# Pair products of 40 embedding fields: split float32 on 128 rows, or plain float32 in the two row halves

**Profiler page.** How to read it: one execution, slowest core, us unless ns; L and a number is a source line. 1 busy time by engine, 2 the same in 40 slices (tenths; PEclk the granted TensorE clock), 3 DMA queues, 4 the chain that set the end, 5 groups by cost and what they waited for, 6 DMA issues and landing times.

```text
span 375.1 us, 5160 instructions
## 1 busy us (share of the span) xinstructions
PE 344.7 (92%) x1846; PEld 204.6 (55%) x1846; DVE 281.2 (75%) x281; ACT 168.1 (45%) x228; POOL 205.3 (55%) x177
## 2 busy tenths in 40 slices
PE   0445899999899999999999999999999999999997
PEld 0333545555455656566565665656556565564874
DVE  1565898878699798888897978979789788885010
ACT  1259986654554475528271814618227124010010
POOL 5788777878778887878885633832203105220000
PEclk9966999999999999999999999999999999999999
DMA  5551942151551665454656240480802501000000
GB/s 134 194 138 41 277 101 74 26 133 28 133 131 27 147 181 133 116 148 98 167 141 170 69 126 13 129 203 24 225 0 64 162 0 58 0 2 0 0 2 0
DMA packets 15077, 35.79 MB, mean 95 GB/s; under 512 B 4622, under 2 KB 4878, under 8 KB 15052
## 3 DMA queue, kind: packets, MB, share of 16 engines
q1 hardware_dynamic: 10316, 30.60, 30.1%
q0 software_dynamic: 4736, 4.86, 5.8%
HBM read 22.34 MB, written 0.00 MB: 60 GB/s over the span
## 4 chain that ended last, share of the span: by engine, by line
PE 70%; POOL 11%; DMA 6%; issue 5%; ACT 4%; DVE 2%; SPq 0%; DVEq 0%; POOLq 0%; ACTq 0%
PE psum L626 22%; PE psum L641 20%; PE psum L627 19%; POOL gathered L412 10%; DMA e_pairs<-in_tbl 5%; PE psum L675 2%; PE psum L667 2%; PE psum L668 2%; PE psum L669 2%; PE psum L597 1%; POOL lo L423 1%; DMA gathered<-in_tbl,ids_sb 1%; DVE prod L563 1%; DVE z_parts L525 1%; ACT e_hi L474 1%
## 5 line engine op out<-in xcount | busy, mean ns | idle before, releaser
L563 DVE TENSOR_TENSOR prod<-psum,e_pairs 128x1024 f32<-128x1024 f32 x200 | 232.3, 1217 | 31.4 <-PE psum L627 30.8
L412 POOL DMA_INDIRECT gathered<-in_tbl,ids_sb x148 | 145.0, 980 | 59.6 <-issue 40.8
L626 PE MATMUL psum<-e_hi,stack 128*128 128x512 f32 x400 | 165.4, 414 | 3.7 <-issue 3.6
L627 PE MATMUL psum<-e_lo,stack 128*128 128x512 f32 x400 | 157.6, 394 | 0.0
L626 PEld LDWEIGHTS psum<-e_hi,stack 128*128 128x128 f32 x400 | 75.5, 189 | 60.0 <-issue 32.9
L641 PE MATMUL psum<-prod,sel_sb 128*32 128x512 f32 x800 | 98.9, 600 | 1.0 <-DVE prod L563 1.0
L627 PEld LDWEIGHTS psum<-e_lo,stack 128*128 128x128 f32 x400 | 75.8, 189 | 13.9
L423 POOL TENSOR_TENSOR lo<-raw,hi 128x1024 fp32r<-128x1024 f32 x21 | 50.5, 2407 | 37.1 <-ACT hi L438 36.8
L474 ACT CAST e_hi<-psum 64x512 fp32r<-64x512 f32 x22 | 12.8, 581 | 91.8 <-PE psum L597 91.5
L444 ACT CAST stack<-raw 64x1024 fp32r<-64x1024 f32 x50 | 52.2, 1047 | 0.7
L641 PEld LDWEIGHTS psum<-prod,sel_sb 128*32 128x32 f32 x800 | 19.6, 109 | 47.2 <-issue 31.3
(11 more groups left out here) (37 smaller groups left out, 158.2 us busy)
## 6 DMA issues: line engine op xcount, KB each, us to landing
raw<-in_chunks SPq DMA_DIRECT2D x29, 512.0 KB, 5.6
stack<-lo SPq DMA_DIRECT2D x50, 256.0 KB, 4.0
gathered<-in_tbl,ids_sb POOLq DMA_INDIRECT x148, 3.7
e_pairs<-in_ids_row SPq DMA_DIRECT2D x3, 250.0 KB
e_pairs<-in_tbl SPq DMA_DIRECT2D x3, 250.0 KB
w_sb<-in_w SPq DMA_DIRECT2D x1, 512.0 KB
ids_sb<-in_idx SPq DMA_DIRECT2D x1, 80.0 KB, 2.0
ident_sb<-in_ident SPq DMA_DIRECT2D x1, 64.0 KB, 13.2
```

What stands on the lines that cost most here:

```text
L412: pool.indirect_dma_start(out=gathered[:, n % G_RING // 2, bt, n % 2, :], out_offset=None, in_=tables[ORDER[n]], in_offset=bass.IndirectOf ...
L563: nc.vector.tensor_tensor(prod[:, n % PROD_RING, :, :], psum[:, u:u + 2, :], e, ALU.mult)\
L626: nc.tensor.matmul(bank, weights, e_hi[:, k % K_RING, :], start=True, stop=False)
L627: last = nc.tensor.matmul(bank, weights, e_lo[:, k % K_RING, :], start=False, stop=True)
```

**Starting point.**

| what | value |
|---|---|
| median of 3 runs | 377.06 us (376.11 to 377.74) |
| span of the profiled execution | 375.1 us |
| PE busy | 344.7 us, 92% |
| DVE busy | 281.2 us, 75% |
| POOL busy | 205.3 us, 55% |
| ACT busy | 168.1 us, 45% |
| chain that ended last, by engine | PE 70%, POOL 11%, DMA 6%, issue 5%, ACT 4%, DVE 2% |
| HBM read | 22.34 MB |

**Task.**

```python
# BATCH 512, 40 fields, embedding width 64, 780 pairs (i < j), 16 dense features
e = jnp.stack([tbl_0[ids[:, 0]], ..., tbl_39[ids[:, 39]]], axis=1)      # 512 x 40 x 64, float32
p, q = e[:, rowidx], e[:, colidx]                                       # 512 x 780 x 64
z = jnp.einsum('bie,fie,bif->bi', p, param, q)                          # param: 64 x 780 x 64
h = jnp.concatenate([z, dense_ctx], axis=1)                             # 512 x 796
h = jnp.maximum(h @ W_top1 + b_top1, 0.0)                               # 796 x 512
h = jnp.maximum(h @ W_top2 + b_top2, 0.0)                               # 512 x 256
y = h @ W_top3                                                          # 256 x 1
```

**Change tried.** The weights and the embeddings are used as plain float32. Fields are taken in couples (2c, 2c+1), in their own order: both are gathered into one 128-column buffer, transposed together, and copied once by ScalarE to e_pairs, with the even field in rows 0 to 63 and the odd one in rows 64 to 127. A slot has one float32 matmul of 64 rows in each row half, one for each field of a couple. Splitting the weights and the embeddings, the one-hot fields and the moves between rows are gone; weights are loaded by DMA alone. Still 200 slots and 100 quads. The sums are issued in sessions of four quads, two slots behind, with twelve product buffers for six; the product banks in PSUM are three pairs from the start. The MLP is as it was, with its weights' split on ScalarE and GpSimd.

```diff
-TILES = []
-for _k in range(1, FIELDS):
-    _ms = list(range((_k + 1) // 2))
-    TILES += [(_k, m) for m in (_ms if _k % 2 else _ms[::-1])]
...
+COUPLES = FIELDS // 2
+SLOTS = []
+for _c in range(1, COUPLES):
+    SLOTS += [(_c, _c, m, m) for m in range(_c)]
+    if _c % 2:
+        SLOTS.append((_c - 1, _c, _c - 1, _c))
...
+NS = len(SLOTS)
+LAST_COUPLE = [max(s[:2]) for s in SLOTS]
...
-RAW_RING, HI_RING, LO_RING, STACK_RING = 3, 2, 2, 5
-G_RING, D_RING, K_RING = 6, 3, 4
-PROD_RING = 6
-ONEHOT_AHEAD, DOUBLED_AHEAD = 1, 1
...
+U_SLOTS = 3
+WEIGHT_RING, G_RING, PROD_RING = 4, 6, 12
+SESSION, BEHIND = 4, 2
+LEAD = 4
+W1_AT = 100
...
-SINGLE_QUADS = 20
-COUPLES = 18
...
+    steps = [("T", 0), ("T", 1)]
+    couples, quads = 2, 0
+    for s in range(NS):
+        if s == W1_AT:
+            steps += [("W", c) for c in range(W1_CHUNKS)]
+        lead = 1 if couples < 15 else LEAD
+        while couples < COUPLES and s + lead < NS and LAST_COUPLE[s + lead] >= couples:
+            steps.append(("T", couples))
+            couples += 1
+        steps.append(("M", s))
+        while quads + SESSION <= QUADS and s >= 2 * (quads + SESSION) - 1 + BEHIND:
+            steps += [("S", q) for q in range(quads, quads + SESSION)]
+            quads += SESSION
+    return steps + [("S", q) for q in range(quads, QUADS)]
...
+            for c in range(COUPLES):
+                if c >= G_RING:
+                    pool.wait_ge(transposed, c - G_RING + 1)
+                for k in (2 * c, 2 * c + 1):
                     for bt in range(BT):
                         pool.indirect_dma_start(
-                            out=gathered[:, n % G_RING // 2, bt, n % 2, :], out_offset=None, in_=tables[ORDER[n]],
-                            in_offset=bass.IndirectOffsetOnAxis(ap=ids_sb[:, bt, ORDER[n]:ORDER[n] + 1], axis=0))\
-                            .then_inc(field_in[n % G_RING], 16)
-                else:
-                    pool.wait_ge(hi_done, n + 1)
-                    if n < CHUNKS:
-                        moved_out(pool, n)
-                        lo_part, hi_part = lo[:, n % LO_RING, :], hi[:, n % HI_RING, :]
-                    else:
-                        lo_part, hi_part = stack[:, n % STACK_RING, 1, :], stack[:, n % STACK_RING, 0, :]
-                    nc.gpsimd.tensor_tensor(lo_part, raw[:, n % RAW_RING, :], hi_part.bitcast(f32), ALU.subtract)\
-                      .then_inc(lo_pool, 1)
+                            out=gathered[:, c % G_RING, bt, k % 2, :], out_offset=None, in_=tables[k],
+                            in_offset=bass.IndirectOffsetOnAxis(ap=ids_sb[:, bt, k:k + 1], axis=0))\
+                            .then_inc(couple_in[c % G_RING], 16)
+            for c in range(W1_CHUNKS):
+                pool.wait_ge(w1_hi_done, c + 1)
+                nc.gpsimd.tensor_tensor(w1_lo[:, c, :], w1_raw[:, c, :], w1_hi[:, c, :].bitcast(f32), ALU.subtract)\
+                  .then_inc(w1_lo_done, 1)
...
-            def hi_parts(c):
...
-            def stack_hi(c, half):
...
+                if what == "T":
                     act.wait_ge(transposed, n + 1)
+                    nc.scalar.copy(e_pairs[:, n, :], psum[:, E_BANK, :]).then_inc(e_done, 1)
...
+                if what == "M":
                     dve.wait_ge(u_done, n + 1)
-                    pairs_ready(dve, TILES[2 * n + 1][0])
+                    dve.wait_ge(e_done, LAST_COUPLE[n] + 1)
                     if n >= PROD_RING:
                         dve.wait_ge(reduced, (n - PROD_RING) // 2 + 1)
...
+            def transpose_couple(c):
+                if c == 0:
+                    pe.wait_ge(ident_in, 16)
+                else:
+                    pe.wait_ge(e_done, c)
+                pe.wait_ge(couple_in[c % G_RING], 16 * 2 * BT * (c // G_RING + 1))
+                for bt in range(BT):
+                    last = nc.tensor.transpose(psum[:, E_BANK, P * bt:P * (bt + 1)],
+                                               gathered[:, c % G_RING, bt, :, :].rearrange("p o e -> p (o e)"),
+                                               ident_sb[:])
+                last.then_inc(transposed, 1)
...
             def multiply_slot(s):
-                before = last_with(slot_bank, s, slot_bank(s))
-                if before is not None:
-                    pe.wait_ge(prod_done, before + 1)
-                elif slot_bank(s) == E_BANKS[1]:
-                    field_bank_read(pe, last_with(field_bank, FIELDS, E_BANKS[1]))
-                for t in (2 * s, 2 * s + 1):
-                    k = TILES[t][0]
-                    c, u = t // CHUNK, t % CHUNK // 2
-                    if t % CHUNK == 0:
-                        stacked(pe, c)
-                        pe.wait_ge(lo_in[c % STACK_RING], 32 * (c // STACK_RING + 1))
-                    if t == FIRST_TILE[k]:
-                        parts_ready(pe, k)
-                    weights = stack[:, c % STACK_RING, t % 2, P * u:P * (u + 1)]
-                    bank = psum[:, slot_bank(s) + place_in_slot(t), :]
-                    nc.tensor.matmul(bank, weights, e_hi[:, k % K_RING, :], start=True, stop=False)
-                    last = nc.tensor.matmul(bank, weights, e_lo[:, k % K_RING, :], start=False, stop=True)
+                c, at = s // CHUNK, P * (s % CHUNK)
+                if s % CHUNK == 0:
+                    pe.wait_ge(weights_in[c % WEIGHT_RING], 16 * (c // WEIGHT_RING + 1))
+                pe.wait_ge(e_done, LAST_COUPLE[s] + 1)
+                if s >= U_SLOTS:
+                    pe.wait_ge(prod_done, s - U_SLOTS + 1)
+                for o in range(2):
+                    rows = slice(EMB * o, EMB * (o + 1))
+                    last = nc.tensor.matmul(psum[:, slot_bank(s) + o, :], weights[rows, c % WEIGHT_RING, at:at + P],
+                                            e_pairs[rows, SLOTS[s][o], :], start=True, stop=True)
                 last.then_inc(u_done, 1)
             def reduce_quad(q):
...
                 for g in range(4):
-                    t = 4 * q + g
                     last = nc.tensor.matmul(psum[32 * g:32 * g + 32, Z_BANK, :], sel_sb[:, 30 - 2 * w:62 - 2 * w],
-                                            prod[:, (t // 2) % PROD_RING, place_in_slot(t), :],
+                                            prod[:, (2 * q + g // 2) % PROD_RING, g % 2, :],
                                             start=(w == 0), stop=(w == last_window and (g > 0 or q < QUADS - 1)),
                                             skip_group_check=True)
                 last.then_inc(reduced, 1)
...
```

More of the change, by code:

```diff
@@ L37 @@
 PAIRS = FIELDS * (FIELDS - 1) // 2
[L41 to L60, removed]
-TILES = []
-for _k in range(1, FIELDS):
-    _ms = list(range((_k + 1) // 2))
-    TILES += [(_k, m) for m in (_ms if _k % 2 else _ms[::-1])]
[L68 to L71, removed]
+COUPLES = FIELDS // 2
[5 more added lines that the diff above has]
+NS = len(SLOTS)
+NT = 2 * NS
 QUADS = NT // 4
-CHUNK = 16
-CHUNKS = NT // CHUNK
+LAST_COUPLE = [max(s[:2]) for s in SLOTS]
+CHUNK = 8
+CHUNKS = NS // CHUNK
 ZT = 64
@@ L77, with tile @@
 W1_CHUNKS = -(-ZB // 2)
-ALL_CHUNKS = CHUNKS + W1_CHUNKS
 Z_WINDOWS = ZT // 4
 DENSE_ROW = 2 * ((NT % ZT) // 4)
-SMALL_AT = [k for k in range(FIELDS) if is_small(k)]
-GATHERED_AT = [k for k in range(FIELDS) if not is_small(k)]
 def pair_index(i, j):
     return i * (2 * FIELDS - i - 1) // 2 + j - i - 1
+def tile(t):
+    s = SLOTS[t // 2]
+    return 2 * s[t % 2] + t % 2, s[2 + t % 2]
 def z_row(t, half):
     return P * (t // ZT) + 32 * (t % 4) + 2 * ((t % ZT) // 4) + half
-def place_in_slot(t):
-    a, b = TILES[t - t % 2][1], TILES[t - t % 2 + 1][1]
-    return t % 2 if a <= b else 1 - t % 2
@@ L103 @@
-Z_BANK, E_BANKS = 6, (7, 4)
-EARLY_SLOTS, EARLY_FIELDS = 8, 9
-def slot_bank(s):
[L108 to L117, removed]
-RAW_RING, HI_RING, LO_RING, STACK_RING = 3, 2, 2, 5
-G_RING, D_RING, K_RING = 6, 3, 4
-PROD_RING = 6
-ONEHOT_AHEAD, DOUBLED_AHEAD = 1, 1
-FIRST_CHUNKS = {0: 0, 1: 1, 2: 4, 3: 8}
@@ L126 @@
[L126 to L129, removed]
-SINGLE_QUADS = 20
-COUPLES = 18
[L134 to L145, removed]
-def schedule():
[L155 to L197, removed]
@@ L200, in pool_order @@
[L200 to L212, removed]
+Z_BANK, E_BANK = 6, 7
+U_SLOTS = 3
+WEIGHT_RING, G_RING, PROD_RING = 4, 6, 12
@@ L231, in build @@
         dense_sb = sb("dense_sb", [DENSE, BATCH])
[L232 to L240, removed]
-        prod = sb("prod", [P, PROD_RING, 2, BATCH])
-        table_parts = [sb(f"table_parts{i}", [VR, VT, 2 * EMB], f32r) for i in range(2)]
-        z_parts = sb("z_parts", [P, 2 * ZB, BATCH], f32r)
-        z_hi, z_lo = z_parts[:, 0:ZB, :], z_parts[:, ZB:2 * ZB, :]
+        gathered = sb("gathered", [P, G_RING, BT, 2, EMB])
+        e_pairs = sb("e_pairs", [P, COUPLES, BATCH])
+        weights = sb("weights", [P, WEIGHT_RING, CHUNK * P])
+        prod = sb("prod", [P, PROD_RING, 2, BATCH])
+        w1_raw = sb("w1_raw", [P, W1_CHUNKS, 2 * H1])
```

(212 more changed lines are left out.)

81 lines of the change are left out of this document (10 added, 71 removed).

**Estimate beforehand.** The prediction took gathers to bound the start and TensorE the rest: 88 us to saturation, 264 us for 176 slots (to 352) and a tail of 36 sum to 388 us; it predicted 387 us, range 357 to 418.

**After the run.** Change in run time: +2.6%.

The kernel after takes 386.7 us (386.14 to 386.93, 4 runs) where the kernel before takes 377.25 us beside it (376.11 to 377.74, 4 runs). It is 9.4 us slower; the ratio over all these runs is 1.0255, with an interval of 1.0241 to 1.0269. The profiled execution of after spans 384.9 us, 9.8 more than the 375.1 of before.

The account below looks back on a forecast made before the run.

Parts of the forecast that it names:

- the start: Gathering before TensorE saturates: all 40 fields gathered, 10.2 us a couple; forecast to get worse than before.
- The pace of the middle: Slots after TensorE saturates: 1.49 us each, near 1.5 with transposes, against 1.43 before; 176 slots take 264 us.
- the cheaper product: Pair products on TensorE: 0.88 us a slot where they took 0.95, if the row halves run side by side.
- about 1 us of waiting: TensorE's wait in eight slots with a session of four quads, making 8.2 + 3.7 = 11.9 us.
- the case that these waits vanish: Strongest way to the other side: a slot costs TensorE's bare 1.38 us, giving 366 us in all.
- the session's wait for a product: A session of four quads holds TensorE 3.7 us and waits for VectorE's product of two slots earlier.
- The point from which TensorE is busy: TensorE saturates near couple 7, at about 88 us, with some 24 slots before it.
- A couple's gathers: Gathers at the start: (0.98 + 40.8/140) x 8 = 10.2 us a couple.
- The tail: From the last pair products to the end: 36 us, where before it was some 34.
- the longer last session: A last session of four quads raises the time after the last pair products from some 34 to 36 us.

**Why the prediction was right.**

The forecast was 387 us, within 357 to 418, and slower with a chance of 0.67; 386.7 us was measured.

**The main cause of the slowdown is the start.** The kernel after gathers all 40 fields, in couples, before TensorE has enough to do, where the kernel before made three of the first fields without a gather. GpSimd issues a gather every 1.25 us, a couple needs eight, and TensorE waited for gathered rows up to the sixth couple, at 67.7 us, with 11 of the 200 slots issued. At 100 us after had 31 products and before 36; five at 1.48 us are 7.4 us. The gap at the end of the last pair products was still 349.1 - 341.4 = 7.7 us, by this line of the kernel before:

```profile
341.39 1.06 PE L641 MATMUL psum<-prod,sel_sb 128*32 128x512 f32 x8
```

The last sums add 1.0 (a session of four quads where before had two single ones), and the store of the output landed 1.1 us later, for which no run shows a cause; together these are the 9.8 us between the spans. When three fields came by plain loads in place of twelve gathers, the kernel took 370.7 us, 16.0 less, and was 1.7% below the kernel before. That shows that these gathers lie on the path one for one (twelve at 1.25 us are 15), and that they weigh more than the whole slowdown.

**Part of the late start isn't the number of gathers.** The sixth couple came 13.4 us after the fifth, where the four before it came 10.0 apart. The kernel after issues the loads of the MLP's weights at 56.4 to 59.4 us, the kernel before only from 131 us on; from 58 to 62 us the 16 DMA engines were busy throughout, and gathers issued then landed 5.7 to 6.8 us after issue, against 2.5 in the median. TensorE sat idle for 5.3 us, and its granted clock was then 0.50 (the lower level, 1.2 GHz) from 67.6 to 71.0 us and 0.74 from 71 to 76 us: six slots took 7.8 us, where six at 0.86 take 5.2. The seventh couple's last gather was issued at 71.8 us, so its rows were there at about 74.3, and its transpose began at 76.5. So both effects together cost the kernel after some 2 us, as an estimate, beside a gap of 7.7; no run moved these loads.

**The pace of the middle was forecast at 1.5 us a slot against 1.43 before; both ran at 1.48.** Here the forecast was right on after and a little low on before: its 1.43 came from one cycle without a transpose. Plain float32 in the row halves is in fact the cheaper product, though by little. Four slots between two sessions took 315.45 - 311.81 = 3.64 us in the run with sessions of two quads, where four of the kernel before took 261.98 - 258.13 = 3.85 us, up to the sums that begin at 261.98:

```profile
258.13 0.50 PE L626 MATMUL psum<-e_hi,stack 128*128 128x512 f32 x1
```

Inside a block a slot of after takes 0.86 us. With both matmuls of a slot in the same half it took 1.74, and the whole kernel 537.9 us, so the gain rests on the overlap. The Trainium skill, TensorE: Matmul & The Clock Gate, "Why this matters for your kernels", says, without a word on float32, that a matmul of 32 rows alone takes as long as one of 128 and that the gain of small ones is in running them together; the two runs here agree for float32 and 64 rows (1.74 against 0.86).

**The gain is given back in waits for VectorE, and that was sized right.** The forecast had about 1 us of waiting in a cycle of eight slots and one session of four quads, and 11.9 us for the cycle; it is 11.70. With each product halved on VectorE the cycle fell to 10.64 us and the kernel to 367.4 us, close to the 366 us that the forecast gave for the case that these waits vanish. The reason it gave has to be corrected in part: it named the session's wait for a product together with the limit of three bank pairs. Starting the sessions one slot later relative to the products left the cycle at 11.70 us and saved 1.5 us in all, so only the bank pairs matter: a session of 3.57 us lets VectorE (1.15 us a product) run dry, and afterwards TensorE (0.86 a slot) gets three slots ahead and is held to VectorE's pitch. With sessions of two quads a plain cycle of four slots took 5.49 us, 1.37 a slot, and the kernel 377.2 us, the time of the kernel before. So two things are each large enough to undo the slowdown: twelve gathers fewer at the start, or shorter sessions in the middle.

**The point from which TensorE is busy was put later than it was, and the sum held.** The forecast had it at 88 us, at the eighth couple, with 24 slots before it. TensorE's last wait for a gather ended at 67.7 us, with 11 slots issued. But these slots are few, and at 88 us after stood at 23 products, so the sum that went on from there was good. A couple's gathers take 10.0 us in the trace, forecast 10.2 (it divided by 140 gathers where the kernel before has 148).

**The tail came as forecast, in part by luck**: from the end of the last pair products to the end 384.9 - 349.1 = 35.8 us, forecast 36. Of the 2 us that the forecast added for the longer last session, the session took 1.0; the later landing of the store, which it did not name, made up the rest.

That the total is within a microsecond is also part luck. The sum gave 388 us from times of the trace, and the span in the trace is 384.9; the measured time stands 1.8 us above the span. The forecast's pace was a little high (1.5 against 1.48 over 176 slots is 3.5 us) and its count of slots at 88 us one too high (1.5 us the other way).

A transpose costs little in the kernel after: a cycle with one took 11.7 to 12.2 us against 11.7 to 11.9 without, because TensorE waits for VectorE anyway. With sessions of two quads that wait is gone and a transpose cost 0.78 us, which, by the cycle times, is a large part of why they gained 9.5 us and not the 16 expected.

**What to carry to other kernels.**

When a kernel's first stage feeds it piece by piece, work out how much work each piece brings and at which piece the engine saturates: what is saved per unit of work afterwards is worth little if the feeding starts later. Look at what else is loaded in that stage, too. When two engines alternate through a few buffers, a long block on one of them costs more than its own time if the other runs dry meanwhile; compare the block with what the buffers hold (3.57 us against three products of 1.15). Before adding slack to a wait, check that it holds anything: here the block's first instructions needed only products made long before, and another limit, the free buffers, set the pace.

**What the runs showed of the hardware.**

- A float32 matmul of 64 rows and 512 columns took as long as one of 128 rows (1.74 / 2 = 0.87 us, against 7.03 / 8 = 0.88), and two in different row halves ran fully side by side: 0.86 us for both.
- Waits inside a run of matmuls don't show as idle time of PE: between 331.37 and 339.57 us the timeline of after has PE busy throughout, and about 1 us of it was waiting. The Trainium skill, Perfetto Trace Analysis, "Tensor Engine Instruction (MATMUL, LD_WEIGHTS)", says that a matmul's end in a profile is computed and not observed; the spacing of the weight loads here (0.86 us a slot, then 1.13) tells what the ends hide.
- A transpose of a couple between two slots cost 0.78 us where TensorE was the limit (6.27 against 5.49 us a cycle), 0.58 of it up to the start of the next slot (307.46 to 308.04).
- Gathers of 128 rows, issued by GpSimd every 1.25 us, landed 2.5 us after issue in the median, and 5.7 to 6.8 us after it while 2.6 MB of other loads kept the DMA engines busy (58 to 64 us in after).
